# Movie recommender sums: one chunk in four summed by TensorE instead of VectorE, with narrower accumulators and other late loads

## What was changed

Each piece now carries a split of its chunks: a positive number is a run of chunks that VectorE adds in one instruction, -1 is one chunk that VectorE leaves out. TensorE sums such a chunk at once from its float copy, right after its embedding: with a matrix of ones over 256 columns at a time for persons and companies, in one-column matmuls for movies. A full piece is split 3, -1, 3, -1, so the running sums are three chunks wide (1536 columns), also the late one. The last five slots, not three, count as late, with pieces of 6, 5, 5, 4, 3, 3, 2, 1 and 1 chunks in place of 6, 2, 4, 4, 2, 2, 1 and 1; one movie slot of eight fewer precedes them. The late sum's third block is reduced before the last two pieces, its first and second block behind the last embedding. The categories' division comes after the sixth add, not the fourth.

```diff
--- before.py
+++ after.py
@@ -34,13 +34,15 @@
 SLOTS = 5
 UNIT = 2
 FLOAT_UNITS = 8
-GROUP = 4
+BLOCKS = 3
 
 
 @dataclass
 class Piece:
 
     chunks: list
+    split: tuple
     home: str
     slot: int = 0
     at: int = 0
@@ -58,21 +60,24 @@
     return [name for name, n in parts for _ in range(n)]
 
 
-HEAD = [Piece(run_of(("person", 4)), "head_0"), Piece(run_of(("person", 1), ("company", 3)), "head_1")]
-RING = [[run_of(("person", 8))] for _ in range(11)]
-RING += [[run_of(("person", 4), ("company", 4))], [run_of(("company", 8))], [run_of(("company", 4), ("movie", 4))]]
-RING += [[run_of(("movie", 8))] for _ in range(4)]
+FOURS = (3, -1, 3, -1)
+HEAD = [Piece(run_of(("person", 4)), (3, 1), "head_0"), Piece(run_of(("person", 1), ("company", 3)), (1, 3), "head_1")]
+RING = [[(run_of(("person", 8)), FOURS)] for _ in range(11)]
+RING += [[(run_of(("person", 4), ("company", 4)), FOURS)], [(run_of(("company", 8)), FOURS)],
+         [(run_of(("company", 4), ("movie", 4)), FOURS)]]
+RING += [[(run_of(("movie", 8)), FOURS)] for _ in range(3)]
 LATE_FROM = len(RING)
-RING += [[run_of(("movie", n)) for n in slot] for slot in ((6, 2), (4, 4), (2, 2, 1, 1))]
+RING += [[(run_of(("movie", sum(map(abs, split)))), split) for split in slot]
+         for slot in (((3, -1, 1, -1),), ((3, -1, 1),), ((3, 2),), ((3, 1), (3,)), ((3,), (2,), (1,), (1,)))]
 
 PIECES = list(HEAD)
 BEFORE_SLOT = {}
 for _i, _slot in enumerate(RING):
     _at = 0
-    for _chunks in _slot:
+    for _chunks, _split in _slot:
         if _at == 0:
             BEFORE_SLOT[len(PIECES)] = _i - SLOTS
-        PIECES.append(Piece(_chunks, "ring", _i, _at))
+        PIECES.append(Piece(_chunks, _split, "ring", _i, _at))
         _at += len(_chunks) * CHUNK
 assert {n: sum(p.chunks.count(n) for p in PIECES) for n in BIG} == WHOLE
 MIXED_AFTER = 0
@@ -91,22 +96,25 @@
 ADDS = []
 ADDS_TO = {}
+DIRECT = set()
 for _i, _p in enumerate(PIECES):
     _late = _p.home == "ring" and _p.slot >= LATE_FROM
     _c = 0
-    while _c < _p.n:
-        _name = _p.chunks[_c]
-        _n = min(2 if _late else GROUP, _p.chunks[_c:].count(_name))
-        _col = BATCH if _late and _i == N_PIECES - 1 else 0
-        ADDS.append((_i, "late" if _late else _name, _c, _n, _col))
-        _c += _n
+    for _n in _p.split:
+        if _n < 0:
+            DIRECT.add((_i, _c))
+        else:
+            ADDS.append((_i, "late" if _late else _p.chunks[_c], _c, _n, 1 if _i == N_PIECES - 1 else 0))
+        _c += abs(_n)
+    assert _c == _p.n
     ADDS_TO[_i] = len(ADDS)
 
 
-def adds_until(name):
-    return max(k + 1 for k, a in enumerate(ADDS) if a[1] == name)
+def adds_until(name, block=0):
+    return max(k + 1 for k, a in enumerate(ADDS) if a[1] == name and a[4] <= block < a[3] + a[4])
 
 
 def units_until(name):
@@ -115,8 +123,9 @@
 
 
 SUM_AFTER = {"person": units_until("person") + 4, "company": units_until("company") + 4,
-             "movie": UNITS_TO[max(a[0] for a in ADDS if a[1] == "movie")] + 2}
-FINISH_AFTER = {"category": 4, "person": adds_until("person") + 4, "company": adds_until("company") + 4}
+             "movie": UNITS_TO[max(a[0] for a in ADDS if a[1] == "movie")] + 2,
+             "late": UNITS_TO[N_PIECES - 3]}
+FINISH_AFTER = {"category": 6, "person": adds_until("person") + 4, "company": adds_until("company") + 4}
 
 
 def build(nc, x_pieces, x_mixed, x_short, out):
@@ -135,8 +144,7 @@
         mixed = sb("mixed", [P, 2 * BATCH + 4 * FACTORS], I32)
         short = sb("short", [C_ROWS, CHUNK], I32)
         floats = sb("floats", [P, FLOAT_UNITS, UNIT * BATCH])
-        running = {name: sb(f"running_{name}", [P, GROUP * BATCH]) for name in BIG}
-        running["late"] = sb("running_late", [P, 2 * BATCH])
+        running = {name: sb(f"running_{name}", [P, BLOCKS * BATCH]) for name in (*BIG, "late")}
         ones = sb("ones", [P, FACTORS])
         decade_rows = sb("decade_rows", [P, 1])
         movie_rows = sb("movie_rows", [P, 1])
@@ -271,9 +279,9 @@
             def by_factor(sums):
                 return sums.unsqueeze(2).to_broadcast([P, QUARTERS, FACTORS])
 
-            for k, (i, name, c, n, col) in enumerate(ADDS):
+            for k, (i, name, c, n, block) in enumerate(ADDS):
                 dve.wait_ge(loaded[i], 16)
-                total = running[name][:, col:col + n * BATCH]
+                total = running[name][:, block * BATCH:(block + n) * BATCH]
                 if k == 0:
                     nc.vector.tensor_copy(total, indices(i, c, n)).then_inc(summed, 1)
                 else:
@@ -341,12 +349,19 @@
                 embed("movie", short[:, BATCH:CHUNK].bitcast(F32), idx)
                 return sum_by_quarter(movie_sum_ps, idx, ones[0:C_ROWS, 0:1])
 
+            def sum_directly(name, idx):
+                if name == "movie":
+                    return sum_by_quarter(movie_sum_ps, idx, ones[:, 0:1])
+                return multiply(sum_ps[name], ones[:], idx)
+
+            def block_of(name, b):
+                return running[name][:, b * BATCH:(b + 1) * BATCH]
+
             def sum_rows(name):
 
                 pe.wait_ge(summed, adds_until(name))
-                for c in range(GROUP):
-                    last = multiply(sum_ps[name], ones[:], running[name][:, c * BATCH:(c + 1) * BATCH],
-                                    stop=(c == GROUP - 1))
+                for b in range(BLOCKS):
+                    last = multiply(sum_ps[name], ones[:], block_of(name, b), stop=(b == BLOCKS - 1))
                 last.then_inc(row_sums, 1)
 
             for u, (i, c, n) in enumerate(UNITS):
@@ -361,14 +376,12 @@
                 else:
                     if c == 0:
                         pe.wait_ge(loaded[i], 16)
-                    if u == len(UNITS) - 1:
-
-                        pe.wait_ge(summed, len(ADDS) - 1)
-                        sum_by_quarter(movie_sum_ps, running["late"][:, 0:BATCH], ones[:, 0:1])
                     for b in range(n):
                         name = PIECES[i].chunks[c + b]
                         last = embed(name, weights(i, c + b), idx[:, b * BATCH:(b + 1) * BATCH],
                                      stop=(u + 1 == units_until(name) and b == n - 1))
+                        if (i, c + b) in DIRECT:
+                            last = sum_directly(name, idx[:, b * BATCH:(b + 1) * BATCH])
                     last.then_inc(products if u < len(UNITS) - 1 else movie_done, 1)
                 if u + 1 == SUM_AFTER["person"]:
                     sum_rows("person")
@@ -377,12 +390,18 @@
                 if u + 1 == SUM_AFTER["movie"]:
 
                     pe.wait_ge(summed, adds_until("movie"))
-                    for q in range(GROUP):
-                        sum_by_quarter(movie_sum_ps, running["movie"][:, q * BATCH:(q + 1) * BATCH], ones[:, 0:1])
-
-            pe.wait_ge(summed, len(ADDS))
-            sum_by_quarter(movie_sum_ps, running["late"][:, BATCH:2 * BATCH], ones[:, 0:1], closes=True
-                           ).then_inc(row_sums, 1)
+                    for b in range(BLOCKS):
+                        sum_by_quarter(movie_sum_ps, block_of("movie", b), ones[:, 0:1])
+                if u + 1 == SUM_AFTER["late"]:
+
+                    pe.wait_ge(summed, adds_until("late", 2))
+                    sum_by_quarter(movie_sum_ps, block_of("late", 2), ones[:, 0:1])
+
+            pe.wait_ge(summed, adds_until("late", 0))
+            sum_by_quarter(movie_sum_ps, block_of("late", 0), ones[:, 0:1])
+
+            pe.wait_ge(summed, adds_until("late", 1))
+            sum_by_quarter(movie_sum_ps, block_of("late", 1), ones[:, 0:1], closes=True).then_inc(row_sums, 1)
 
 
 def kernel(r_decade_idxs, r_movie_idxs, r_category_idxs, r_person_idxs, r_company_idxs,
```

## The computation

```python
d, m, c, p, q = (t.astype(jnp.float32) for t in (decade_idxs, movie_idxs, category_idxs, person_idxs, company_idxs))
# widths: decade 12, movie 7500, category 32, person 12500, company 2500; each W is [width, 64]
decades = _norm_rows(d @ W_dec, jnp.sum(d, axis=1))
movies = m @ W_mov
decades = _norm_rows(decades, jnp.sum(m, axis=1))
categories = _norm_rows(c @ W_cat, jnp.sum(c, axis=1))
persons = _norm_rows(p @ W_per, jnp.sum(p, axis=1))
companies = _norm_rows(q @ W_com, jnp.sum(q, axis=1))
return jnp.concatenate([decades, movies, categories, persons, companies], axis=1)
# _norm_rows(emb, s): emb / s, and emb where s is 0
```

## The kernel as it stood

| | |
|---|---|
| median of 3 runs | 141.06 us (140.67 to 141.15) |
| profiled execution, own time | 140.06 us |
| its span | 138.3 us |
| TensorE busy (matmul) | 104.5 us, 76% |
| VectorE busy | 110.5 us, 80% |
| ScalarE busy | 87.9 us, 64% |
| moved | 52.80 MB, mean 382 GB/s |
| chain that ended last | VectorE 47%, DMA 42%, TensorE 4% |

### Its profile

One profiled execution on the slowest core, in us unless ns is written; L12 is line 12 of the kernel. 1 busy time (PEld: TensorE's weight loads), 2 busy tenths in 40 slices (PEclk: granted clock), 3 DMA queues, 4 the chain that ended last, 5 costly groups with the idle time before them and its releaser, 6 DMA issues.

```text
span 138.3 us, 2181 instructions
## 1 busy us (share of the span) xinstructions
PE 104.5 (76%) x912; PEld 59.0 (43%) x912; DVE 110.5 (80%) x71; ACT 87.9 (64%) x92; POOL 5.0 (4%) x13
## 2 busy tenths in 40 slices
PE   0099999999949659569587595995995959799640
PEld 0056575666424324224234243652642434656330
DVE  0307399999987979879779788799999999989872
ACT  3365373775955957858659568586595699977000
POOL 8600000000000000000000000000000000000000
PEclk9999655899999999999999999999999999959995
DMA  4999999999999999999999999999999999994002
GB/s 128 412 429 427 427 431 427 427 432 432 426 432 432 432 432 437 437 415 437 432 432 424 427 421 418 427 427 427 421 432 427 415 421 412 414 399 174 0 0 76
DMA packets 4937, 52.80 MB, mean 382 GB/s; under 512 B 560, under 2 KB 1200, under 8 KB 1984
## 3 DMA queue, kind: packets, MB, share of 16 engines
q1 hardware_dynamic: 4784, 52.53, 90.3%
q10 hardware_dynamic: 144, 0.13, 0.3%
HBM read 52.01 MB, written 0.66 MB: 381 GB/s over the span
## 4 chain that ended last, share of the span: by engine, by line
DVE 47%; DMA 42%; PE 4%; issue 2%; SPq 1%; ACT 1%; DVEq 1%; ACTq 0%
DMA ring<-x_piece 42%; DVE running_movie L284 15%; DVE running_person L284 13%; DVE running_late L284 9%; DVE inverse L261 4%; PE emb_ps_person L306 3%; DVE running_company L284 2%; DVE divisor L260 1%; DVE is_zero L259 1%; PE movie_sum_ps L318 1%; ACT floats L241 1%; DVEq L283 1%; SPq L196 1%; PE emb_ps_movie L306 0%; DVE result_person L266 0%
## 5 line engine op out<-in xcount | busy, mean ns | idle before, releaser
L241 ACT CAST floats<-ring 128x1024 f32<-128x1024 int32 (+1 forms) x84 | 80.8, 1032 | 33.8 <-DMA ring<-x_piece 32.0
L284 DVE TENSOR_TENSOR running_person<-running_person,ring 128x2048 f32<-128x2048 f32 x23 | 52.7, 2292 | 10.2 <-DMA ring<-x_piece 8.9
L306 PE MATMUL emb_ps_person<-floats,ring 128*64 128x256 f32 x368 | 45.1, 396 | 12.9 <-ACT floats L241 12.9
L306 PEld LDWEIGHTS emb_ps_person<-floats,ring 128*64 128x64 f32 x368 | 23.9, 140 | 34.3 <-ACT floats L241 24.9
L306 PE MATMUL emb_ps_movie<-floats,ring 128*64 128x256 f32 x232 | 29.6, 405 | 5.0 <-ACT floats L241 4.9
L306 PEld LDWEIGHTS emb_ps_movie<-floats,ring 128*64 128x64 f32 x232 | 15.7, 143 | 17.7 <-ACT floats L241 11.4
L284 DVE TENSOR_TENSOR running_movie<-running_movie,ring 128x2048 f32<-128x2048 f32 x9 | 20.6, 2292 | 1.0
L284 DVE TENSOR_TENSOR running_late<-running_late,ring 128x1024 f32<-128x1024 f32 (+1 forms) x12 | 13.6, 1137 | 1.6
L284 DVE TENSOR_TENSOR running_company<-running_company,ring 128x2048 f32<-128x2048 f32 x4 | 9.2, 2293 | 1.8 <-DMA ring<-x_piece 1.6
L306 PE MATMUL emb_ps_person<-floats,head 128*64 128x256 f32 x20 | 4.8, 645 | 7.0 <-ACT floats L241 7.0
L306 PE MATMUL emb_ps_company<-floats,ring 128*64 128x256 f32 x64 | 8.0, 389 | 1.6 <-ACT floats L241 1.6
(11 more groups left out here) (62 smaller groups left out, 42.2 us busy)
## 6 DMA issues: line engine op xcount, KB each, us to landing
ring<-x_piece SPq DMA_DIRECT2D x18, 2304.0 KB, 22.3
head<-x_piece SPq DMA_DIRECT2D x2, 1152.0 KB, 6.8
ring<-x_piece SPq DMA_DIRECT2D x2, 1152.0 KB, 19.0
ring<-x_piece SPq DMA_DIRECT2D x1, 1728.0 KB, 18.4
ring<-x_piece SPq DMA_DIRECT2D x3, 576.0 KB, 15.3
mixed<-x_mixed SPq DMA_DIRECT2D x1, 640.0 KB, 6.4
ring<-x_piece SPq DMA_DIRECT2D x2, 288.0 KB, 15.7
out<-result_category SPq DMA_DIRECT2D x1, 128.0 KB, 14.5
```

What stands on the lines that cost most here:

```text
L241: nc.scalar.copy(unit_floats(u)[:, 0:n * BATCH], indices(i, c, n)).then_inc(converted, 1)
L284: nc.vector.tensor_tensor(total, total, indices(i, c, n), ALU.add).then_inc(summed, 1)
L306: last = nc.tensor.matmul(ps[h * FACTORS:(h + 1) * FACTORS, :], w, idx[:, h * HALF:(h + 1) * HALF], start=start, stop=stop)
```

## Expected

Loads bound most of the span, VectorE's backlog the end. 126.1 + 0.7 + 0.5 + 1.2 put the final division at 128.5 instead of 135.15 us; less 0.6 for lag, 6.0 us saved: 135.0 us, range 133.5 to 138.5.

## Timing with the edit

Run time went down by 4.3%.

The changed kernel takes 134.90 us (134.75 to 135.15) against 141.09 us before (140.67 to 141.15): a ratio of 0.957, 95% interval 0.954 to 0.960, or 6.2 us less. The profiled executions differ by less: 135.15 and 140.06 us, with spans of 133.3 and 138.3 us.

The account below looks back on a forecast made before the run.

Parts of the forecast that it names:

- VectorE's backlog behind the loads: Kernel's tail: VectorE, fallen behind the loads, was to account for 6 to 7 us, gone before the end after the change.
- their rate of 428 GB/s: Load stream: no byte changes, so loads stay as before and still end near 126 us.
- An add of 1536 columns: VectorE's adds: about 1.75 us each, against 2.29 us for 2048 columns.
- The forecast of 3.5 us for two such adds: VectorE per eight chunks: 3.5 instead of 4.6 us, against 5.5 us of load.
- eight chunks with two direct sums: TensorE per eight chunks: up from 3.8 to about 4.8 us, under 5.5 us of load at full clock.
- A direct sum of a movie chunk: TensorE in the movies: 16 one-column matmuls, about 0.5 us.
- The step that failed: Kernel's end: last landing 126.1, cast or add 0.7, embedding 0.5, two blocks of sums 1.2, so division at 128.5 us.
- 0.6 us in reserve for a lag: Kernel's end: 0.6 of the 6.6 us gain left to a small lag of TensorE, giving 6.0 us saved.
- The way to the other side: Movie loads: direct sums hold the clock at 0.50, TensorE ends over 10 us late, about 150 us; slower given 0.06.

## Looking back

### Why the prediction was right, and where its sum was off

**The cause, as forecast: VectorE's backlog behind the loads.** Before, VectorE ended its last add at 134.11 us of a 138.3 us span, while the loads had ended before 127 us. The change takes one chunk in four from it, its last add ends at 129.15 us, 5.0 us earlier, and the final division starts 5.0 us earlier too: behind the last add the kernels take 1.04 and 0.97 us. The prediction took the last but one add, which ended at 133.3 us, for the last, and so put the backlog at 6 to 7 us; it was about 8 us, some 3 of which are still there after the change. The loads kept their rate of 428 GB/s and ended in the same window, as forecast. The Trainium skill (Perfetto Trace Analysis, section Roofline) puts the ceiling of one core's 16 DMA engines at about 435 GB/s, and the trace agrees within 2%.

**Where the backlog came from, which the prediction did not say.** During the persons VectorE waits for loads, so time saved there is worth nothing: with direct sums for the persons alone the kernel took 141.00 us, and with direct sums and new late pieces for everything else but the persons 134.89 us, the whole gain. Behind the persons two divisions of 3.2 us each (91.09 to 94.24 and 103.72 to 106.88 us) fall into a stretch in which VectorE's adds fill 4.8 of the 5.5 us that eight chunks take to load. Of 6.3 us only 0.7 us for each full slot could be made up before. With adds of three chunks it is 1.7 us, by two adds of 1.76 us and their gaps of 0.13 us, and VectorE is level with the loads again at 116.5 us. Leaving the two inverses out of the kernel before gave 136.86 us, 4.1 us of the 6.2. The late pieces alone, with three of their 30 chunks summed directly, gave 138.16 us, 2.8 us. What the direct sums in the full slots give with the old late pieces was not measured.

**The sizes of the adds and sums held.** An add of 1536 columns was forecast at about 1.75 us and took 1.759. The Trainium skill (VectorE: DVE Perf Modes, section on the TRN2 errata) gives an fp32 add of two tensors of N columns as (N+151)/0.96 ns, an estimate of 1757 ns here and 2291 ns for 2048 columns. The trace agrees, with 1759 and 2292. The forecast of 3.5 us for two such adds left out the gaps: from start to start an add takes 1.89 us, so two take 3.8 us, still under the 5.5 us of the load. TensorE was forecast at 4.8 us for eight chunks with two direct sums; 228 matmuls in 25.63 us make 4.5 us at 40 each, under the 5.5 us of the load. A direct sum of a movie chunk was forecast at 0.5 us and took 0.59.

**The step that failed: what is left at the end.** The prediction let the last cast or add follow the last load by 0.7 us, added the embedding and two blocks of sums, and so put the final division at 128.5 us of the span, with 0.6 us in reserve for a lag; it came at 130.12 us, 1.0 us later than with the reserve. The 0.7 us is the term that was too small: VectorE's last add ended some 3 us behind the last load. Two things are late, not one. VectorE is level at 116.5 us but is then handed five chunks at once and has 12.63 us of adds left, with the loads over before 127 us; TensorE meets its own delay behind the movies' accumulator sums, where its clock fell. Neither alone sets the end. With those sums moved apart, between wide matmuls, TensorE ran at a clock of 1.00 and caught up, and the time stayed at 134.86 us. With the two inverses left out of the changed kernel VectorE had 5.3 us less to do, still waited for the five chunks until 116.41 us, and the time stayed at 134.99 us. With the sums moved apart and the pieces of five and of four chunks loaded in two parts each, VectorE no longer waited but was busy from 110.79 to 128.86 us, and the time was 134.65 us. Landing of whole pieces, amount of VectorE work, and the casts with what TensorE does behind them thus lie close together: in these three runs the final division started at 129.77 to 129.94 us instead of 130.12. Taking all away at once was not tried, so how near the loads the end can come stays open.

**Why the total fitted all the same.** The sum was made from the profiled execution before, which took 140.06 us, 1.0 us less than the median of 141.09; the one after took 0.25 us more than its median. So the profiled pair differs by 4.9 us and the medians by 6.2. The forecast of 135.0 us, 6.1 under the median, missed 1 us at the end of the span and gained it back here, which its sum did not foresee: that it came within 0.1 us of the 134.90 measured is luck. A likely source is the closing stage before: there TensorE idles for 3.4 us, waiting for VectorE, and then does the last sums and embedding. From the end of VectorE's last add but one, for which TensorE waits, to the division it took 1.86 us in the profiled execution before, at a clock of mostly 1.00. With direct sums for persons alone that add ends at 133.34 us and the closing instructions are the same, but TensorE had idled for 5.1 us; that execution (141.19 us) had a clock of 0.50 from 131 to 135 us, and it took 2.90 us (start:end, length, busy time of TensorE, its weight loads, VectorE, ScalarE and GpSimd, then the clock, the DMA share and GB/s):

```profile
131.00:133.00 2.00, 0.00 (x0) 0.00 (x0) 1.73 (x3) 0.00 (x0) 0.00 (x0) 0.50 0.00 0
133.00:135.00 2.00, 1.52 (x20) 1.39 (x22) 1.02 (x2) 0.00 (x0) 0.00 (x0) 0.50 0.00 0
```

After, TensorE works up to the last add and its clock stays at 1.00 there; the times scatter by 0.4 us instead of the 1.7 us of the kernel before (139.91 to 141.61, over more executions). That the slower executions before all had the low clock at the end is argued, not shown: their mean granted clock over the whole execution does not set them apart (0.932 to 0.966 in those above 141 us, 0.923 to 0.978 in those below 140.7 us).

**The way to the other side did not open.** The forecast feared that direct sums for movies, one-column matmuls, would hold TensorE at half clock through the movies, for about 150 us. From 100 to 115 us, with a direct sum after every fourth chunk, the clock is 1.00. Among the movies it fell to 0.50 only behind the accumulator sums, where 64 such matmuls stand in a row (16 of a direct sum and 48 of the accumulator), and 16 wide matmuls then took 3.41 us instead of 1.78. With the accumulator sums moved apart the clock stayed at 1.00 and the time at 134.86 us, so the fall cost nothing at the end.

### What to carry to other kernels

Time saved on an engine that waits for loads was worth nothing up to its last wait: find that wait, and count only the work behind it. An engine that needs 4.8 of every 5.5 us keeps up, but it makes up a long operation in its path by 0.7 us at a time; move work off it in that stretch, and not over the whole kernel. At the end of a stream the size of the last loads counts with the work: a piece is added only once all of it has landed, and an engine that is hardly faster than the loads, as VectorE was here behind 116.5 us, does not make that delay up. And the last link that a chain of waits shows of an engine need not be its last instruction: here one more add followed.

### What the runs showed of the hardware

The same order of TensorE's instructions from the movies on gave two clocks. Behind the 64 one-column matmuls at 113 to 115 us the changed kernel ran at 0.50 from 117 to 119 us. With persons added by VectorE alone, and the movies the same, it stayed at 1.00 (windows of that kernel: start:end, length, busy time of TensorE, its weight loads, VectorE, ScalarE and GpSimd, then the clock, the DMA share and GB/s):

```profile
113.00:115.00 2.00, 2.00 (x68) 1.96 (x66) 1.87 (x2) 1.81 (x2) 0.00 (x0) 1.00 0.99 417
...
117.00:119.00 2.00, 2.00 (x34) 1.49 (x32) 1.87 (x2) 2.00 (x3) 0.00 (x0) 1.00 0.98 409
```

With two inverses of VectorE left out of the changed kernel, and TensorE's instructions all the same, the clock stayed at 1.00 from 117 to 119 us as well:

```profile
117.00:119.00 2.00, 2.00 (x32) 1.47 (x30) 1.87 (x2) 1.98 (x3) 0.00 (x0) 1.00 0.99 402
```

The same 16 wide matmuls took 3.56 us in the changed kernel and 1.93 us with persons added by VectorE alone (timelines of TensorE, in this order):

```profile
116.02 3.56 PE L314 MATMUL emb_ps_movie<-floats,ring 128*64 128x256 f32 x16
...
116.11 1.93 PE L314 MATMUL emb_ps_movie<-floats,ring 128*64 128x256 f32 x16
```

TensorE had no wait right before the fall: its last one ended at 106.61 us (0.68 us), in the other kernel at 106.70 us (0.74 us). The two kernels take the same time, 134.90 and 134.89 us. So a clock that falls in a trace is to be judged by what the end waits for, and one trace does not show that it falls in every execution.
